# A four-kind attention stack on one core: q split, feed-forward mixing and normalisation moved to GpSimd, and V products of one kind taken one key tile at a visit

**Profile.** How to read it: one execution, slowest core, us unless ns; L and a number is a source line. 1 busy time by engine, 2 the same in 40 slices (tenths; PEclk the granted TensorE clock), 3 DMA queues, 4 the chain that set the end, 5 groups by cost and what they waited for, 6 DMA issues and landing times.

```text
span 2235.2 us, 44908 instructions
## 1 busy us (share of the span) xinstructions
PE 1868.8 (84%) x16093; PEld 828.4 (37%) x16093; DVE 1701.8 (76%) x4085; ACT 1272.1 (57%) x2893; POOL 409.7 (18%) x520
## 2 busy tenths in 40 slices
PE   1699898888898889888888888898889889888874
PEld 0133333344343223232333444333334445555542
DVE  6798886777788888877767778887877658787752
ACT  0255567788565555545558888565555436554440
POOL 4111112211111111121322211111111221122212
PEclk9699999899899999999999999999999889998985
DMA  1321233343112121212123332121212212322100
GB/s 54 91 70 42 58 89 102 91 109 84 41 41 62 59 69 50 69 47 54 48 74 103 101 94 75 48 59 58 62 54 80 72 45 80 91 85 61 56 23 12
DMA packets 126630, 148.81 MB, mean 67 GB/s; under 512 B 42487, under 2 KB 103074, under 8 KB 126406
## 3 DMA queue, kind: packets, MB, share of 16 engines
q1 hardware_dynamic: 123360, 142.99, 22.1%
q0 software_dynamic: 1344, 2.08, 0.5%
q10 hardware_dynamic: 1704, 0.87, 0.2%
HBM read 101.65 MB, written 43.71 MB: 65 GB/s over the span
## 4 chain that ended last, share of the span: by engine, by line
PE 45%; DVE 30%; issue 9%; ACT 6%; DMA 4%; POOL 3%; SPq 1%; POOLq 0%; ACTq 0%; DVEq 0%
PE n_ps_o L1288 13%; DVE n_neg_max L1951 13%; PE n_ps_st L810 5%; PE n_ps_max L810 5%; PE n_ps_max L1030 3%; PE n_ps_max L807 3%; ACT n_probs L1431 3%; DVE n_probs L1974 2%; DVE n_o_t L1986 2%; PE n_ps_max L1245 2%; DVE n_stats L1619 2%; PE n_ps_st L807 2%; ACT n_probs L1446 1%; PE n_ps_max L1020 1%; PE n_ps_max L1084 1%
## 5 line engine op out<-in xcount | busy, mean ns | idle before, releaser
L1431 ACT ACTIVATE n_probs<-n_ps_st 128x512 f32<-128x512 f32 (+3 forms) x2048 | 1009.0, 525 | 791.9 <-PE n_ps_st L810 334.0
L1951 DVE TENSOR_REDUCE n_neg_max<-n_ps_max 128x1 f32<-128x512 f32 x1376 | 887.0, 667 | 277.6 <-PE n_ps_max L810 100.4
L810 PE MATMUL n_ps_st<-w_q_ring,w_k_ring 98*128 98x512 bf16 (+7 forms) x1536 | 502.5, 337 | 17.2 <-ACT n_probs L1431 14.1
L1288 PE MATMUL n_ps_o<-n_probs,w_vx 128*9 128x512 f32 (+3 forms) x4096 | 450.4, 561 | 0.4 <-ACT n_probs L1431 0.4
L810 PE MATMUL n_ps_max<-w_k_ring,w_q_ring 96*128 96x512 bf16 (+3 forms) x1024 | 347.1, 357 | 56.1 <-DVE n_neg_max L1951 23.3
L1974 DVE SCALAR_TENSOR_TENSOR n_probs<-n_probs,w_alpha,n_ps_max 128x256 f32<-128x256 f32 (+3 forms) x512 | 263.2, 535 | 100.2 <-PE n_ps_max L1247 69.1
L1446 ACT ACTIVATE n_probs<-n_probs 128x256 f32<-128x256 f32 (+3 forms) x512 | 255.0, 502 | 1.4 <-DVE n_probs L1974 1.1
L807 PE MATMUL n_ps_max<-w_k_ring,w_q_ring 96*32 96x512 bf16 x2048 | 218.8, 403 | 25.4 <-DVE n_neg_max L1951 12.5
L807 PE MATMUL n_ps_st<-w_q_ring,w_k_ring 98*32 98x512 bf16 x2048 | 214.4, 398 | 1.1 <-ACT n_probs L1446 1.1
L810 PEld LDWEIGHTS n_ps_st<-w_q_ring,w_k_ring 98*128 98x128 bf16 (+1 forms) x1536 | 154.1, 101 | 155.8 <-ACT n_probs L1431 63.8
L810 PEld LDWEIGHTS n_ps_max<-w_k_ring,w_q_ring 96*128 96x128 bf16 x1024 | 102.2, 100 | 258.1 <-DVE n_neg_max L1951 98.3
(11 more groups left out here) (290 smaller groups left out, 2156.8 us busy)
## 6 DMA issues: line engine op xcount, KB each, us to landing
w_q_ring<-q_scratch SPq DMA_DIRECT2D x384, 96.0 KB
w_k_ring<-k_scratch SPq DMA_DIRECT2D x96, 288.0 KB
n_hq_ring<-u_scratch SPq DMA_DIRECT2D x96, 156.0 KB
k_scratch<-n_k_parts SPq DMA_DIRECT2D x32, 384.0 KB, 3.7
q_scratch<-n_q_parts SPq DMA_DIRECT2D x32, 384.0 KB, 2.6
w_k_ring<-k_scratch SPq DMA_DIRECT2D x96, 96.0 KB
u_scratch<-n_k_parts SPq DMA_DIRECT2D x8, 288.0 KB
u_scratch<-n_k_parts SPq DMA_DIRECT2D x24, 96.0 KB
```

What stands on the lines that cost most here:

```text
L810: return nc.tensor.matmul(out, stack[:, j, P * t:P * t + P], moving, start=True, stop=stop)
L1288: last = nc.tensor.matmul(ps_o[32 * j:32 * j + HD + 1, q0:T], vx[:, r % V_RING, k, GH * g + j, :], probs[(16 * G + GH * k + j) % P_RING][: ...
L1431: return nc.scalar.activation(probs[e % P_RING][:, 0:n], ps_st[:, e % SB, 0:n], function)
L1951: v.tensor_reduce(neg_max[:, n % 2, qt, heads[0]:heads[-1] + 1], ps_max[:, r % RB, 0:keys * len(heads)].rearrange("p (j k) -> p j k", k=keys),
```

**Starting point.**

| | before |
|---|---|
| time, median of 3 runs | 2242.65 us (2241.96 to 2244.97) |
| the profiled execution's own time | 2236.99 us |
| span in the profile | 2235.2 us |
| PE busy (16093 matmuls) | 1868.8 us, 84% |
| DVE busy | 1701.8 us, 76% |
| ACT busy | 1272.1 us, 57% |
| POOL busy | 409.7 us, 18% |
| chain that ended last | PE 45%, DVE 30%, issue 9%, ACT 6%, DMA 4%, POOL 3% |
| mean granted TensorE clock | 0.923 of full speed |

**Task.**

```python
# normalisation ahead of each attention and feed-forward
xn = (x - mean(x)) / sqrt(var(x) + 1e-5)
# feed-forward with token shift
x_prev = concatenate([zeros, x[:, :-1, :]], axis=1)
xr = mu_r * x + (1.0 - mu_r) * x_prev
xk = mu_k * x + (1.0 - mu_k) * x_prev
r = sigmoid(xr @ W_r.T)
out = r * (square(relu(xk @ W_k.T)) @ W_v.T)
# attention, per head; the kinds differ in the scores
probs = softmax(scores(q, k)); o = probs @ v
```

**Patch.** The normalisation of x is two GpSimd operations over all 512 columns (subtract the mean, multiply by the reciprocal root). The q split runs on GpSimd behind the k split. The feed-forward's token shift becomes five GpSimd operations (a difference, and a multiply and an add for each of r and k), after which TensorE needs one product instead of two for each; r comes first, then k. The V products of "bits" runs are issued for one key tile at a visit instead of two. The tick counts of the stages grow (`rope` 15 to 17, `bits` 19 to 22, `flat` 11 to 13, `alibi` 12 to 13, `ffn` 6 to 12), with the windows of the side chains as long as before, and many ScalarE and VectorE steps that read a side bank move 0.2 of a tick earlier.

```diff
-STEPS = {"load": 3, "ln": XN_AT + 4, "rope": 15, "bits": 19, "flat": 11, "alibi": 12, "post": 2, "post_flat": 8,
-         "ffn": 6, "store": 1, "moe": 14, "prep": 6, "fetch": 1, "gate": 22, "expert": 17}
+STEPS = {"load": 3, "ln": XN_AT + 4, "rope": 17, "bits": 22, "flat": 13, "alibi": 13, "post": 2, "post_flat": 8,
+         "ffn": 12, "store": 1, "moe": 14, "prep": 6, "fetch": 1, "gate": 22, "expert": 17}
...
-    pv_at = {16 * G + 4 * (kt + PV_KT - 1) + PV_LAG: (G, kt) for G in range(NG) for kt in range(0, TT, PV_KT)}
+    def visit(G):
+        return 1 if kind_of(G) == "bits" else PV_KT
+    pv_at = {16 * G + 4 * (kt + visit(G) - 1) + PV_LAG: (G, kt) for G in range(NG) for kt in range(0, TT, visit(G))}
...
 # TensorE, feed-forward
-                    nc.tensor.matmul(ps_c[:], w.wk_cur[:], cur, start=True, stop=False)
-                    nc.tensor.matmul(ps_c[:], w.wk_prev[:], xnT[:, 0:T], start=False, stop=True
-                                     ).then_inc(c.ffn_ps, 1)
-                    yield 1.5
-                    ps_c = claim(("ffn", s, f, 1), c.tanh_r, n + 1)
+                    yield 4.4
+                    pe.wait_ge(c.mixed, 5 * n + 3)
+                    ps_c = claim(("ffn", s, f, 0), c.tanh_r, n + 1)
                     for t in range(TT):
-                        out = ps_c[:, P * t:P * t + P]
-                        nc.tensor.matmul(out, tok(t), w.wr_cur[:], start=True, stop=False)
-                        last = nc.tensor.matmul(out, xnT[:, P * t:P * t + P], w.wr_prev[:], start=False, stop=True)
+                        last = nc.tensor.matmul(ps_c[:, P * t:P * t + P], mid[:, P * t:P * t + P], w.w_r[:],
+                                                start=True, stop=True)
                     last.then_inc(c.ffn_ps, 1)
-                    yield 4
+                    yield 6.6
+                    pe.wait_ge(c.mixed, 5 * n + 5)
+                    ps_c = claim(("ffn", s, f, 1), c.relu, n + 1)
+                    nc.tensor.matmul(ps_c[:], w.w_k[:], act_b[:], start=True, stop=True).then_inc(c.ffn_ps, 1)
+                    yield 10
...
 # GpSimd, ln
-                    for t in range(XN_DVE, TT):
-                        last = g_.tensor_scalar(xn[s % SLOTS][:, t, :], x[s % SLOTS][:, t, :], mv[:, t, 0:1], rstd[:, t:t + 1],
-                                                ALU.subtract, ALU.mult)
-                    last.then_inc(c.xn_rest, 1)
+                    y = xn[s % SLOTS][:]
+                    g_.tensor_tensor(y, x[s % SLOTS][:], mv[:, :, 0:1].to_broadcast([P, TT, D]), ALU.subtract
+                                     ).then_inc(c.xn, 1)
+                    pool.wait_ge(c.xn, 2 * no.ln[s, n] + 1)
+                    g_.tensor_tensor(y, y, rstd[:].unsqueeze(2).to_broadcast([P, TT, D]), ALU.mult).then_inc(c.xn, 1)
...
+                def split_q(s, a, at):
+                    yield at
+                    n = no.qk[s, a]
+                    pool.wait_ge(*qk32_ready(s, a, 1))
+                    if n > 0:
+                        pool.wait_ge(c.q_out, 16 * n)
...
+                    split(qk32[1][:], rest[1][:], parts[1], c.q_split, 3 * n, c.q_parts)
...
 # GpSimd, feed-forward
+                    g_.tensor_tensor(act_a[:], cur, prev, ALU.subtract).then_inc(c.mixed, 1)
...
+                    g_.tensor_tensor(mid[:], act_a[:], w.mu_r[:, 0:1].to_broadcast([P, T]), ALU.mult).then_inc(c.mixed, 1)
...
+                    g_.tensor_tensor(mid[:], mid[:], prev, ALU.add).then_inc(c.mixed, 1)
+                    yield 2.8
+                    g_.tensor_tensor(act_b[:], act_a[:], w.mu_k[:, 0:1].to_broadcast([P, T]), ALU.mult).then_inc(c.mixed, 1)
...
+                    g_.tensor_tensor(act_b[:], act_b[:], prev, ALU.add).then_inc(c.mixed, 1)
...
 # VectorE, ln
-                    yield XN_AT
-                    dve.wait_ge(c.rstd, k + 1)
-                    for t in range(XN_DVE):
-                        last = v.tensor_scalar(xn[s % SLOTS][:, t, :], x[s % SLOTS][:, t, :], mv[:, t, 0:1], rstd[:, t:t + 1],
-                                               ALU.subtract, ALU.mult)
-                    last.then_inc(c.xn, 1)
...
 # VectorE, q split: removed
-                    yield from split(qk32[1][:], rest[1][:], parts[1], c.q_split, 3 * n, c.q_parts, at)
```

More of the change, by code:

```diff
@@ L48 @@
 V_RING = 4
-XN_DVE, XN_AT = 3, 5
+XN_AT = 5
 P_RING = 18
@@ L185, in setup @@
     loads.append((w.k_ring[MAX_ROW:MAX_ROW + 2], d.max_ones))
-    for n in ("wr_cur", "wr_prev", "wk_cur", "wk_prev"):
-        w[n] = sb(n, [P, D])
+    load("w_r", [P, D], d.W_rT)
+    load("w_k", [P, D], d.W_kT)
+    load("mu_r", [P, 1], col(d.mu_r))
+    load("mu_k", [P, 1], col(d.mu_k))
     w.inv_beta = sb("inv_beta", [P, 1])
@@ L570, in chain_end @@
         return int(first + pace * chain_steps(n)) + 1
-    count = {}
+    count, stored_before = {}, {}
     no = Views(ln={}, norm={}, qk={}, qk_mats={}, rope={}, bits={}, flat={}, post={}, upd={}, ffn={}, moe={})
@@ L589, in layers @@
                 number("ffn", (s, i))
+                stored_before[s, i] = count.get("moe", 0)
                 number("upd", (s, 2 * i + 1))
@@ L734, in layers @@
         c = Views()
-        for name in ("ln_stats", "ln_mv", "var_eps", "rstd", "xn", "xn_rest", "xnT_ps", "xnT", "qk_ps", "qk_ev", "qk32",
+        for name in ("ln_stats", "ln_mv", "var_eps", "rstd", "xn", "xnT_ps", "xnT", "qk_ps", "qk_ev", "qk32",
                      "k_split", "q_split", "k_parts", "q_parts", "k_out", "q_out", "v_ps", "v_ev", "proj_ps", "x_upd",
-                     "ffn_ps", "relu", "k_act", "tanh_r", "rv", "sw_ps", "sw_th", "sw_u", "sw_w", "z", "zT_ps", "zT",
+                     "ffn_ps", "mixed", "relu", "k_act", "tanh_r", "rv", "sw_ps", "sw_th", "sw_u", "sw_w", "z", "zT_ps", "zT",
                      "sh_ps", "sh", "x_new", "shared_stored",
-                     "hs_ps", "hs", "u_ps", "u32", "hk_split", "u_split", "hk_parts", "u_parts", "hk_out", "u_out",
+                     "hs_ps", "hs_ones", "hs", "u_ps", "u32", "hk_split", "u_split", "hk_parts", "u_parts", "hk_out", "u_out",
                      "y", "y_mv", "mean_ps", "mean", "var_in", "var_ps", "y_var", "y_eps", "y_rstd", "y_norm",
@@ L870, in rope_ @@
                 def rope_(s, a):
-                    yield from write_parts(s, a, (11, 13))
+                    yield from write_parts(s, a, (9, 14))
                 def plain(s, a):
-                    yield from write_parts(s, a, (8, 10) if kinds[a] == "alibi" else (8, 9))
+                    yield from write_parts(s, a, (8, 12))
                 def bits_(s, a):
-                    yield from write_parts(s, a, (8, 9))
+                    yield from write_parts(s, a, (8, 12))
                     n = no.bits[s]
-                    yield 17
+                    yield 20
                     sp.wait_ge(c.hk_parts, n + 1)
                     sp.dma_start(d.hk_scratch[n].rearrange("i c t -> c i t"), hk_parts).then_inc(c.hk_out, 16)
-                    yield 18
+                    yield 20.5
                     sp.wait_ge(c.u_parts, n + 1)
@@ L1284, in times_v @@
                             pe.wait_ge(o_read, G)
-                    for k in range(kt, kt + PV_KT):
+                    for k in range(kt, kt + visit(G)):
                         q0 = P * k if causal(kind) else 0
@@ L1317, in ln @@
                 def ln(s, n):
-                    yield XN_AT + 3
+                    yield XN_AT + 2.8
                     act.wait_ge(c.xnT_ps, no.ln[s, n] + 1)
@@ L1337, in rope_ @@
                 def rope_(s, a):
-                    yield from take_v(s, a, 7)
+                    yield from take_v(s, a, 6.8)
                 def plain(s, a):
@@ L1343, in plain @@
                     for which in range(2):
-                        yield 1.5 * which + 1
+                        yield 1.5 * which + 0.8
                         act.wait_ge(c.qk_ps, no.qk_mats[s, a] + which + 1)
@@ L1362, in plain @@
                     if kinds[a] != "alibi":
-                        yield from take_v(s, a, 4)
+                        yield from take_v(s, a, 3.8)
                 def bits_(s, a):
                     yield from plain(s, a)
-                    yield 5.5
+                    yield 5.3
                     n = no.bits[s]
                     act.wait_ge(c.hs_ps, n + 1)
-                    act.wait_ge(c.q_split, 3 * no.qk[s, a] + 1)
+                    act.wait_ge(c.hs_ones, n + 1)
                     nc.scalar.activation(hs[0:2 * NHEX], side_bank("bits", s, a, 3)[0:2 * NHEX, :], ACT.Tanh).then_inc(c.hs, 1)
-                    yield 8
+                    yield 7.8
                     act.wait_ge(c.u_ps, n + 1)
@@ L1380, in ffn @@
                 def ffn(s, f):
-                    yield 1
+                    yield 5.2
                     act.wait_ge(c.ffn_ps, 3 * no.ffn[s, f] + 1)
-                    nc.scalar.activation(act_a[:], side_bank("ffn", s, f, 0), ACT.Relu).then_inc(c.relu, 1)
-                    yield 2.5
```

(57 more changed lines are left out.)

36 lines of the change are left out of this document (10 added, 26 removed).

**Estimate beforehand.** The prediction took TensorE to bound the kernel (busy 84% of the span), with VectorE the second limit. Its terms, 35 + 15 + 20 - 5 = 65 us saved, gave about 2178 us, between 2130 and 2225 us.

**Outcome.** Faster: a run takes 3.4% less time than it did.

The kernel after takes 2164.33 us (median of 4 runs, 2160.83 to 2167.34) against 2242.31 us before (median of 4 runs, one more than in the table of before): 78 us less, a ratio of 0.9662 with a 95% interval of 0.9623 to 0.9701. The profiled execution took 2160.83 us, with a span of 2159.0 us at a mean granted TensorE clock of 0.940 (0.923 before).

What follows compares the result with a forecast made beforehand.

Steps and rivals of the forecast that it cites:

- the two reliefs: Feed-forward products leave TensorE, 35 us counted; normalisation and q split leave VectorE, 15 + 20 us of TensorE idle time back.
- the loss that it put at 5 us: At the start, the q split follows the k split on GpSimd: 5 us lost.
- the smallest clause of the forecast: The smaller V visits help with TensorE's waits for bias products and row maxima; no size of their own.
- a term of 20 us for waits of TensorE: Bias products waiting 25.5 us for VectorE's combination in "bits", and like waits for row maxima: 20 us counted back.
- two rows to 42 us: Feed-forward products taken from TensorE: 24.7 + 17.7 = 42 us, run with no idle time before them.
- the allowance of 7 us: Feed-forward products on TensorE: of the 42 us taken off, only 35 us counted off the path.
- over 110 us were counted: VectorE loses the normalisation, 55.6 us, and the q split with two casts: over 110 us, some 7% of its work.
- the 15 us: Transposes of x wait 48.8 us for VectorE's normalisation; of the 30 us outside the longest wait, 15 come back.
- the longest of these waits, 18.8 us: One wait of the transposes of x for the normalisation, assumed at the start: 18.8 us, expected to stay.
- GpSimd at a third of the span: GpSimd takes on roughly 300 us of mixing, normalising and q splits, yet stays off the path except at the start.
- The way to a slower kernel that the forecast named: GpSimd's order delays 64 transposes some 1.5 us each: 96 us against 42 saved, near 2297 us; chance of slower 0.10.

**Why the prediction was right in sign and size, and where it was not.**

The forecast was 2178 us between 2130 and 2225, and faster; the kernel takes 2164.33 us. That the size came out near is luck in good part. The forecast had no term for what gave most, 45 us; the two reliefs (products taken from TensorE, work taken from VectorE), for which it counted 35 + 35 = 70 us, gave 46 us together; and the loss that it put at 5 us was some 14.

**The main cause was the smallest clause of the forecast.** Taking the V products (`probs` with V) of "bits" runs one key tile at a visit is worth 45 to 46 of the 78 us: with that part alone undone the kernel took 2209.3 us instead of 2164.3, and with that part alone added to the old kernel it took 2196.5 instead of 2242.6. The forecast had it as a help inside a term of 20 us for waits of TensorE. The step that failed is where it looked: for engines to relieve, by shares of the whole span, and not for when TensorE does its work. In the "bits" stages the engines behind TensorE stood because their tiles came late. ScalarE, which takes a tanh and an exponent for each tile, waited 70.6 us ahead of the 128-column tiles in the two stages, 22.0 us with that part alone added, and 17.0 us in the kernel after. VectorE, which combines the tanh with a bias tile from TensorE, waited 69.1 us there for bias tiles, and 42.4 us with that part alone added. The two stages went from 256.7 to 232.8 us and from 244.9 to 228.2 us by that part alone, 40.6 us together, where the whole span lost 40.1 us between the two traces.

In one group at the full clock ScalarE is then busy 11.65 of 11.82 us and VectorE 11.54. Of the two ScalarE is the nearer limit: with the normalisation and the q split back on VectorE and off GpSimd, VectorE is busy some 12 us more in each "bits" stage, and the stages take only 225.4 and 222.2 us instead of 224.7 and 221.1. That ScalarE binds is argued from this and from its busy time, which stays at 195 to 197 us in each of these traces; no run made ScalarE faster. The Trainium skill, in Perfetto Trace Analysis, section Optimization Strategy under Identifying Performance Opportunities, says that the most contended engine can change over time and asks for the gaps on it within its regime; this trace agrees, with ScalarE at 57% of the span before but 99% of that group.

**Why one key tile at a visit helps.** TensorE used to take the 512- and the 384-column products in one go just where the score tiles are 128 columns wide, so that the three banks of finished score tiles hold the least work for ScalarE. The first of the two now runs four ticks earlier. Two visits that only split the pair by one tick gave nothing (2237.6 us against 2238.1), and four evenly spread visits, two ticks later than in the change, gave some 10 us (ratio 0.9952): what counts is that products are issued earlier. That it is the 512-column product and not the 256-column one, which also moved up by four ticks, is argued from where the wait sat. That the three banks hold less work among narrow tiles is argued from the widths; that the wait sits there, and moves with the visits, is shown. Some of the gain goes with the clock: the granted clock in the two stages rose from 0.89 and 0.94 to 0.96 and 0.99 with the visits alone. From one group at the full clock in both kernels, which lost 0.87 us, some 28 us are estimated to be there without any change of clock. What raised the clock was not tried.

**The feed-forward products taken from TensorE.** The forecast added two rows to 42 us and counted 35 of them. The sum was wrong: the products of the current and the previous token overlap in the trace (one starts while the other still runs), so that the four rows of them, 87.2 us added up, cover 66.2 us, and the two that stay cover 35.7 us. Some 30.5 us were taken off. With as many products put back alone the kernel is 32 us slower (2196.7 us), so the 35 us were near, and nearly all of the work was on the path, as the forecast had it; the allowance of 7 us happened to cover most of the overlap.

**The relief of VectorE.** The forecast counted 35 us, as idle time of TensorE that comes back: 15 from the transposes of x, 20 from bias products and row maxima. With the normalisation and the q split back on VectorE the kernel is 27 us slower (2191.5 us), so the size was nearly right, but the way was not. VectorE's busy time fell by 89.9 us, where over 110 us were counted. The transposes wait 52.8 us for GpSimd where they waited 48.8 us for VectorE, so the 15 us never came; the longest of these waits, 18.8 us, stayed as forecast (19.2 us). The waits for row maxima rose from 35.8 to 40.2 us. The bias products wait 13.3 us instead of 25.5, but 15.7 us with the work back on VectorE and 22.0 us with the V products back to two key tiles at a visit, so most of that fall belongs to the visits. TensorE's idle time is 358.8 us, and 356.0 us with the work back on VectorE: none of the 27 us is idle time. What the relief changed is TensorE's busy time for the same matmuls, 1800.2 us instead of 1829.4, at a granted clock of 0.940 instead of 0.930, most of it in the "flat" stages and the first "rope" stage. Why that time fell was not tried.

**What the forecast left out of the sum.** The terms do not add. Put back together, products and VectorE work cost 46 us and not 32 + 27; that each shortens a stretch in which the other engine also waits is a guess. And a kernel that keeps the visits, the mixing on GpSimd and the longer stages, but has both kinds of work back, takes 2210.1 us, some 14 us more than the visits alone (16 us by the ratios); the forecast had 5 us, all of it at the start, where the first product of maxima begins at 69.2 instead of 67.5 us, 1.7 us later. In the traces the loss lies in the two "rope" stages, 251.4 and 303.5 us against 245.3 and 289.9. So the parts are 46 (visits) - 14 (mixing and longer stages) + 46 (both reliefs) = 78 us; they close because they are differences of the same medians, which is no check of them. How the 14 us part between the mixing, the stages and the moved ticks was not tried.

**GpSimd beside the path.** The forecast had GpSimd at a third of the span (it is 32%) and off the path except at the start. The second half missed: its share of the chain that ended last went from 3% to 11%, and the reciprocal root and the two normalising operations are 2% each. What this costs was not measured by itself. The way to a slower kernel that the forecast named, GpSimd's order holding up each normalisation by 1.5 us, did not come: the transposes wait 4 us more in all.

**What to carry to other kernels.**

Shares of the whole span hid what mattered here. Cut the trace by stage and look for an engine whose busy time stays the same while the stage could shrink around it, then ask what it waits for, by tile width. A long piece of TensorE work that feeds nobody at once belongs where its neighbours have the most work in their buffers; in this kernel moving it up by four ticks took 46 us off with the same 16093 matmuls. The rows of pipelined matmuls overlap, so see what they cover together before adding them. Reliefs of two engines that wait for each other are not to be added: 32 and 27 us alone were 46 us together here.

**What the runs showed of the hardware.**

A VectorE instruction that reads two operands from SBUF grew when GpSimd had more to do, and the one that reads its operand from PSUM did not. Groups by line, before and then after:

```profile
L1965 DVE TENSOR_TENSOR n_max_parts<-n_neg_max,n_max_parts 128x16 bf16<-128x16 f32 x96 | 21.7, 226 | 0.0
```

```profile
L1954 DVE TENSOR_REDUCE n_neg_max<-n_ps_max 128x1 f32<-128x512 f32 x1376 | 881.5, 667 | 288.4 <-PE n_ps_max L806 111.3 <-PE n_ps_max L1214 98.9 <-PE n_ps_max L803 75.8
...
L1968 DVE TENSOR_TENSOR n_max_parts<-n_neg_max,n_max_parts 128x16 bf16<-128x16 f32 x96 | 34.8, 362 | 0.1
```

The small subtraction of the maxima's parts went from 226 to 362 ns (237 ns with the normalisation and the q split back on VectorE), while the row maximum, one operand from PSUM and more than half of VectorE's work, kept its 667 ns. Taken one by one, the subtractions without a GpSimd instruction beside them took 165 ns on average before (72 of 96) and 164 ns after (49 of 96); the 47 with one beside them after took 568 ns on average. The row maximum took 664 ns without and 670 ns with one beside it. The Trainium skill, in GPSIMD Engine Reference, section Key points, says that GpSimd shares its SBUF interfaces with VectorE, with contention for instructions that have two SBUF inputs; the 226 and 362 ns agree, and here that is 13 us of VectorE's busy time in all. The cast ahead of that subtraction, which reads one operand from SBUF, grew too, from 200 to 242 ns.
